# Pairwise bilinear products: PSUM fills signalled and freed by single banks instead of by slots of two

## The diff under test

The semaphore `freed` of a slot becomes two, one for each bank. TensorE awaits each bank's own semaphore just before its first write to that bank. VectorE and ScalarE empty a fill bank by bank, each after that bank's own `filled`, and raise that bank's `freed`; runs that crossed the middle of a fill are cut there. ScalarE's copy of turned x becomes two, one for each bank. Stores and GpSimd await bank 1.

```diff
@@ -72,6 +72,12 @@
     return out
 
 
+def banks(fill):
+
+    cuts = (fill * FILL, fill * FILL + BANK_PAIRS, (fill + 1) * FILL)
+    return list(zip(cuts, cuts[1:]))
+
+
 def ring_runs(tile, lo, hi):
 
 
@@ -127,7 +133,8 @@
         ident_ready = sem("ident_ready")
 
         filled = [sem(f"filled{h}") for h in range(2)]
-        freed = [sem(f"freed{s}") for s in range(SLOTS)]
+
+        freed = [[sem(f"freed{s}_{h}") for h in range(2)] for s in range(SLOTS)]
         multiplied = sem("multiplied")
         stored = [sem(f"stored{r}") for r in range(RING)]
         block = ctx.enter_context(nc.Block())
@@ -155,7 +162,7 @@
             def store(tile, c):
                 last = ((c + 1) * CHUNK - 1) // FILL
                 by_vector = PLACE["products", tile, max(n for n in range(last + 1) if n not in TO_SCALAR)]
-                sp.wait_ge(freed[by_vector % SLOTS], by_vector // SLOTS + 1)
+                sp.wait_ge(freed[by_vector % SLOTS][1], by_vector // SLOTS + 1)
                 sp.wait_ge(multiplied, tile * len(TO_SCALAR) + sum(n <= last for n in TO_SCALAR))
                 r = (tile * STORES + c) % RING
                 sp.dma_start(y[tile, c, :, :], in_ring(r * CHUNK, CHUNK)).then_inc(stored[r], 16)
@@ -179,18 +186,20 @@
 
         @block.tensor
         def _(pe):
-            def transposes(slot, buf, part):
+            def transposes(slot, buf, part, uses):
                 lo, hi = part
                 for at, e in enumerate(range(lo, hi)):
                     for h in range(2):
                         rows = slice(h * D, (h + 1) * D)
                         to = h * PIECE + at * D
+                        if at == 0:
+                            wait_for_freed(slot, h, uses)
                         turn = nc.tensor.transpose(psum[:, slot, to:to + D], x_sb[rows, buf, e * D:(e + 2) * D],
                                                    ident[rows, rows])
                         if e == hi - 1:
                             turn.then_inc(filled[h], 1)
 
-            def multiply(slot, fill):
+            def multiply(slot, fill, uses):
                 halves = [runs(fill * FILL + h * BANK_PAIRS, fill * FILL + (h + 1) * BANK_PAIRS, BANK_PAIRS)
                           for h in range(2)]
                 for together in zip_longest(*halves):
@@ -199,40 +208,37 @@
                             continue
                         lo, hi = run
                         rows = slice(h * D, (h + 1) * D)
+                        if lo % BANK_PAIRS == 0:
+                            wait_for_freed(slot, h, uses)
                         col = (fill * BANK_PAIRS + lo % BANK_PAIRS) * D
                         product = nc.tensor.matmul(in_psum(slot, lo, hi), x_t[rows, LEFT[lo] + 1 - h, :],
                                                    w_sb[rows, col:col + (hi - lo) * D], start=True, stop=True)
                         if hi % BANK_PAIRS == 0:
                             product.then_inc(filled[h], 1)
 
-            seen = [0] * SLOTS
-
-            def wait_for_freed(slot, times):
-                if times > seen[slot]:
-                    seen[slot] = times
-                    pe.wait_ge(freed[slot], times)
+            seen = [[0, 0] for _ in range(SLOTS)]
+
+            def wait_for_freed(slot, half, times):
+                if times > seen[slot][half]:
+                    seen[slot][half] = times
+                    pe.wait_ge(freed[slot][half], times)
 
             pe.wait_ge(ident_ready, 1)
             pe.wait_ge(x_padded, 1)
             for n, (kind, tile, which) in enumerate(ORDER):
                 slot = n % SLOTS
-                wait_for_freed(slot, n // SLOTS)
                 if kind == "products":
                     if tile == 0 and which in W_GROUPS:
                         pe.wait_ge(w_loaded[W_GROUPS.index(which)], 16)
                     for part in parts_for(tile, which):
-                        wait_for_freed(part % SLOTS, part // SLOTS + 1)
-                    multiply(slot, which)
+                        wait_for_freed(part % SLOTS, 1, part // SLOTS + 1)
+                    multiply(slot, which, n // SLOTS)
                 else:
                     if tile == 0 and which[0] == 0:
                         pe.wait_ge(x_head_loaded, 16)
                     elif which[0] == (16 if tile == 0 else 0):
                         pe.wait_ge(x_loaded[tile % X_BUFS], 16 * (tile // X_BUFS + 1))
-                    transposes(slot, tile % X_BUFS, which)
-
-        def wait_for_fill(engine, n):
-            for h in range(2):
-                engine.wait_ge(filled[h], n + 1)
+                    transposes(slot, tile % X_BUFS, which, n // SLOTS)
 
         def wait_for_ring(engine, tile, fill, waited):
             for c in range(fill * FILL // CHUNK, ((fill + 1) * FILL - 1) // CHUNK + 1):
@@ -247,16 +253,20 @@
             for n, (kind, tile, which) in enumerate(ORDER):
                 if kind == "turn":
                     lo, hi = which
-                    wait_for_fill(act, n)
-                    turned = psum[:, n % SLOTS, :].rearrange("p (h e b) -> p e h b", h=2, b=D)
-                    nc.scalar.copy(x_t[:, lo:hi, :].rearrange("p e (h b) -> p e h b", h=2),
-                                   turned[:, 0:hi - lo, :, :]).then_inc(freed[n % SLOTS], 1)
+
+                    act.wait_ge(filled[0], n + 1)
+                    act.wait_ge(filled[1], n + 1)
+                    turned = psum[:, n % SLOTS, :].rearrange("p (h e b) -> p h e b", h=2, b=D)
+                    for h in range(2):
+                        nc.scalar.copy(x_t[:, lo:hi, h * D:(h + 1) * D],
+                                       turned[:, h, 0:hi - lo, :]).then_inc(freed[n % SLOTS][h], 1)
                 elif which in TO_SCALAR:
-                    wait_for_fill(act, n)
                     wait_for_ring(act, tile, which, waited)
-                    for lo, hi, at in ring_runs(tile, which * FILL, (which + 1) * FILL):
-                        last = nc.scalar.copy(in_ring(at, hi - lo), in_psum(n % SLOTS, lo, hi))
-                    last.then_inc(freed[n % SLOTS], 1)
+                    for h, (first, end) in enumerate(banks(which)):
+                        act.wait_ge(filled[h], n + 1)
+                        for lo, hi, at in ring_runs(tile, first, end):
+                            last = nc.scalar.copy(in_ring(at, hi - lo), in_psum(n % SLOTS, lo, hi))
+                        last.then_inc(freed[n % SLOTS][h], 1)
 
         @block.vector
         def _(dve):
@@ -268,13 +278,15 @@
                     dve.wait_ge(x_head_loaded, 16)
                 if tile == 0 and which == 1:
                     dve.wait_ge(x_loaded[0], 16)
-                wait_for_fill(dve, n)
                 wait_for_ring(dve, tile, which, waited)
-                for first, end, at in ring_runs(tile, which * FILL, (which + 1) * FILL):
-                    for lo, hi in runs(first, end, PAIRS):
-                        last = nc.vector.tensor_tensor(in_ring(at + lo - first, hi - lo), in_psum(n % SLOTS, lo, hi),
-                                                       right_factors(tile, lo, hi), ALU.mult)
-                last.then_inc(freed[n % SLOTS], 1)
+                for h, bank in enumerate(banks(which)):
+                    dve.wait_ge(filled[h], n + 1)
+                    for first, end, at in ring_runs(tile, *bank):
+                        for lo, hi in runs(first, end, PAIRS):
+                            last = nc.vector.tensor_tensor(in_ring(at + lo - first, hi - lo),
+                                                           in_psum(n % SLOTS, lo, hi),
+                                                           right_factors(tile, lo, hi), ALU.mult)
+                    last.then_inc(freed[n % SLOTS][h], 1)
 
         @block.gpsimd
         def _(pool):
@@ -287,7 +299,7 @@
             for tile in range(TILES):
                 for fill in TO_SCALAR:
                     n = PLACE["products", tile, fill]
-                    pool.wait_ge(freed[n % SLOTS], n // SLOTS + 1)
+                    pool.wait_ge(freed[n % SLOTS][1], n // SLOTS + 1)
                     for first, end, at in ring_runs(tile, fill * FILL, (fill + 1) * FILL):
                         for lo, hi in runs(first, end, PAIRS):
                             here = in_ring(at + lo - first, hi - lo)
```

## The program it belongs to

```python
B, F, D = 2048, 32, 64                   # inputs [2048, 32, 64]
P = F * (F - 1) // 2                     # 496 pairs, W [496, 64, 64]
idx_i, idx_j = np.triu_indices(F, k=1)
vi, vj = inputs[:, idx_i, :], inputs[:, idx_j, :]
y = jnp.einsum('bpd,pde->bpe', vi, W) * vj    # [2048, 496, 64], 260 MB
```

## Baseline

| what | value |
|---|---|
| median of 3 runs | 688.44 us (688.4 to 688.5) |
| the profiled execution | 688.38 us, span 686.4 us |
| busy: TensorE matmul, VectorE | 543.5 us (79%), 472.4 us (69%) |
| busy: GpSimd, ScalarE | 274.0 us (40%), 177.3 us (26%) |
| HBM read, written | 24.90 MB, 260.05 MB; 415 GB/s over the span |
| chain that ended last | DMA 69%, TensorE 13%, VectorE 10%, issue 3% |

### Profiler output for the unedited kernel

The page is one execution under the profiler, slowest core; times in us unless marked ns, Lnnn a source line. Parts: engine busy times, 40 slices in busy tenths (PEclk is TensorE's granted clock), DMA queues, the critical chain, the costliest instruction groups (busy, mean ns, idle before and its releaser), DMA issues.

```text
span 686.4 us, 9780 instructions
## 1 busy us (share of the span) xinstructions
PE 543.5 (79%) x3904; PEld 366.7 (53%) x3904; DVE 472.4 (69%) x816; ACT 177.3 (26%) x192; POOL 274.0 (40%) x183
## 2 busy tenths in 40 slices
PE   5879888688887788698886988868888688888850
PEld 3655555556455555465553755545555555555530
DVE  2668777668757687487865788657787577778670
ACT  3222322132222223222322232222222223222210
POOL 1444534154442444334443344443434345343530
PEclk9999999899998999999999899989999899999995
DMA  8999999999999999999999999999999999999995
GB/s 348 434 432 429 432 429 422 432 432 430 425 431 430 436 421 393 435 430 420 420 388 423 434 414 420 390 441 416 439 418 393 425 432 415 420 414 417 414 418 248
DMA packets 12860, 285.56 MB, mean 416 GB/s; under 512 B 1424, under 2 KB 1424, under 8 KB 1936
## 3 DMA queue, kind: packets, MB, share of 16 engines
q1 hardware_dynamic: 12816, 284.96, 98.1%
HBM read 24.90 MB, written 260.05 MB: 415 GB/s over the span
## 4 chain that ended last, share of the span: by engine, by line
DMA 69%; PE 13%; DVE 10%; issue 3%; ACT 1%; POOL 1%; DVEq 0%; ACTq 0%; SPq 0%
DMA y<-ring 69%; PE psum L203 12%; DVE ring L275 10%; PE psum L188 1%; POOL ring L294 1%; DMA x_sb<-x 1%; ACT ring L258 0%; ACT x_t L252 0%; ACT L252 0%; DVEq L242 0%; DVEq L235 0%; DVEq L98 0%; ACTq L235 0%; SPq L159 0%
## 5 line engine op out<-in xcount | busy, mean ns | idle before, releaser
L203 PE MATMUL psum<-w_sb,x_t 64*128 64x512 f32 (+7 forms) x2880 | 518.3, 497 | 111.5 <-DVE ring L275 106.9
L275 DVE TENSOR_TENSOR ring<-psum,x_sb 128x1024 f32<-128x1024 f32 (+15 forms) x816 | 472.4, 651 | 194.1 <-DMA y<-ring 137.0
L203 PEld LDWEIGHTS psum<-w_sb,x_t 64*128 64x128 f32 x2880 | 319.2, 198 | 256.5 <-DVE ring L275 165.4
L294 POOL TENSOR_TENSOR ring<-ring,x_sb 128x1024 f32<-128x1024 f32 (+5 forms) x176 | 273.1, 1567 | 386.8 <-ACT ring L258 386.8
L258 ACT COPY ring<-psum 128x1024 f32<-128x1024 f32 x112 | 113.4, 1013 | 426.2 <-PE psum L203 309.4
L252 ACT COPY x_t<-psum 128x768 f32<-128x768 f32 (+1 forms) x79 | 67.4, 854 | 48.5 <-PE psum L188 48.5
L188 PEld LDWEIGHTS psum<-ident,x_sb 64*128 64x128 f32 x1024 | 55.1, 148 | 40.2 <-issue 21.2
L188 PE MATMUL psum<-ident,x_sb 64*128 64x64 f32 x1024 | 53.6, 234 | 8.5 <-DMA x_sb<-x 8.5
L252 ACT ACT_TABLE_LOAD x1 | 1.3, 1283 | 6.6 <-PE psum L188 6.6
L281 POOL MEMSET ident<- 128x128 f32 x1 | 0.2, 205 | 0.3 <-POOLq L308 0.3
L282 POOL MEMSET x_sb<- 128x256 f32 x1 | 0.3, 317 | 0.0
## 6 DMA issues: line engine op xcount, KB each, us to landing
y<-ring SPq DMA_DIRECT2D x64, 3968.0 KB, 18.2
x_sb<-x SPq DMA_DIRECT2D x15, 1024.0 KB, 23.4
w_sb<-w SPq DMA_DIRECT2D x4, 1024.0 KB, 12.6
w_sb<-w SPq DMA_DIRECT2D x2, 1280.0 KB, 20.6
w_sb<-w SPq DMA_DIRECT2D x1, 768.0 KB, 7.7
x_sb<-x SPq DMA_DIRECT2D x1, 544.0 KB, 4.5
w_sb<-w SPq DMA_DIRECT2D x1, 512.0 KB, 5.6
x_sb<-x SPq DMA_DIRECT2D x1, 480.0 KB, 6.3
```

The lines of the kernel that those rows point to most:

```text
L203: product = nc.tensor.matmul(in_psum(slot, lo, hi), x_t[rows, LEFT[lo] + 1 - h, :], w_sb[rows, col:col + (hi - lo) * D], start=True, stop= ...
L275: last = nc.vector.tensor_tensor(in_ring(at + lo - first, hi - lo), in_psum(n % SLOTS, lo, hi), right_factors(tile, lo, hi), ALU.mult)
L294: last = nc.gpsimd.tensor_tensor(here, here, right_factors(tile, lo, hi), ALU.mult)
```

## Expected

The prediction took the kernel to be bound by its output traffic on the DMA queue. 688.4 us plus 0.9 us at the end, less a tenth or two for earlier starts, gave 689.2 us, range 687.0 to 693.0.

## Timing with the edit

Run time stayed within half a per cent, up by 0.14%.

The changed kernel takes 689.49 us (median of 22 runs, 689.22 to 689.68), the kernel before 688.50 us (22 runs, 688.14 to 689.03): a ratio of 1.0014, 95% interval 1.0008 to 1.002. So it is slower by 1.0 us, by 0.5 to 1.4 us with the interval.

The account below looks back on a forecast made before the run.

Parts of the forecast that it names:

- The kernel is bound by its own stores, and what TensorE gains lies in their shadow: Whole kernel: store and load queue fills 98.1% of sixteen DMA engines' span; shorter TensorE waits for freed slots stay hidden.
- the small gain that was expected: TensorE's waits: a bank comes back half a fill earlier, about 0.6 us, mostly lost because both banks fill nearly together.
- Some 360 runs are cut in two, at 151 ns each, 54 us of VectorE: VectorE runs across a fill's middle: splitting adds about 54 us, mostly hidden in 137.0 us of waiting for stores.
- The further work isn't hidden at the end: After VectorE's last wait for a store: six or seven split fills delay the last store, adding about 0.9 us.
- SyncE's wait of 9.7 us at the end: Kernel's end: taken as the last store landing 9.7 us after issue, with no other transfer to hide behind.
- The strongest way to a clearly slower end: Each tile's last chunk: VectorE takes 9.8 us against a store's 9.7, leaving the queue dry at boundaries; about 694 us.

## Review

### Why the prediction came out at the right time for the wrong reason

Forecast were 689.2 us, in a range of 687.0 to 693.0; measured were 689.49. The direction and the size of the loss were right, but by luck: the step that was to bring the loss brought none.

*The kernel is bound by its own stores, and what TensorE gains lies in their shadow.* Right. TensorE's waits for VectorE fell from 106.9 to 68.5 us, more than the small gain that was expected, and bought nothing; the DMA queue stayed at 98% of its engines' span.

*Some 360 runs are cut in two, at 151 ns each, 54 us of VectorE.* The count was right (363). The price was mis-sized: VectorE's busy time rose from 472.4 to 492.5 us, 55 ns a cut. The 151 ns came from the mean durations of recorded instructions (2 x 684 ns less 1217 ns), and records of neighbours overlap: the durations of the products before add up to 532 us, in 472 us of busy time. The Trainium skill, on the page Perfetto Trace Analysis (Optimizing Scalar/DVE Operations), says that a profiled instruction's latency is about twice the engine's own overhead, because the part in which the write is acknowledged overlaps with the next instruction. This trace agrees in direction; here 151 ns by the records are 2.7 times the 55 ns of busy time.

*The further work isn't hidden at the end: 0.9 us of VectorE ahead of the last store move the end by 0.9 us.* This is the step that failed. With VectorE's products cut in the last of the 16 tiles alone, VectorE's last stretch was the same 9.30 us as with the whole change, 0.38 us more than the 8.92 before and not 0.9, and the kernel took 688.56 us beside 688.52: +0.04 us. The prediction had read SyncE's wait of 9.7 us at the end as the time of the last store with the queue to itself. That wait ended when the store ahead of it landed; a second one, for the last store, follows it:

```profile
SPq L98 <- DMA y<-ring: 9.3, 1, 9.3
```

So the last store landed 19.4 us after it went out (666.6 and 686.0 us). When it goes out, all 16 DMA engines still have packets of the store ahead, one of them until 676.1 us. This one has work for longer than VectorE is late, and it alone is still busy after 680.1 us (a DMA share of 0.05).

*The strongest way to a clearly slower end, a queue run dry at tile boundaries (694 us).* It didn't come: the stretch at 600 us had a DMA share of 0.78 before and 0.94 after.

The main cause of the loss is the 575 semaphore updates and 183 instructions that the change adds, through one slow DMA engine. This engine sends its store packets in 1.222 us where the median of all is 1.175. It is the last to finish each store but the first few, and followed packet by packet it has no gap, so each delay of it goes straight to the end. What delays it was measured one thing at a time:

- Each further instruction costs about 2 ns. The change's cuts without its signals, 554 instructions more on VectorE and ScalarE, cost 1.18 us (2.1 ns each). Two kernels left VectorE, ScalarE and TensorE as they were: 784 tiny memsets on GpSimd cost 1.43 us (1.8 ns each), 1121 waits on GpSimd for a semaphore long raised cost 2.12 us (1.9 ns each).
- Each further semaphore update costs about 1 ns. With 1314 more on TensorE instructions that were there already, awaited by nobody, the kernel took 1.36 us more.

For the change itself, 183 x 1.9 + 575 x 1.0 ns are 0.9 us of the 1.0 measured (interval 0.5 to 1.4). The same prices give 1.4 us for raising one semaphore a fill in place of two, which took away 451 instructions and 575 updates and saved 1.58 us. The single prices are rough, as each of these times has an interval some 1.2 to 1.6 us wide; that three runs agree on the first, and that both sums come out, is what supports them.

What exactly lengthens this engine's packets is open. The Trainium skill, on the page Runtime: NRT & Kernel Launch (Instruction fetch mechanics), says that engines fetch their instructions by DMA in blocks of 16 KiB for 256 instructions. The trace agrees with its 30 packets of 16 KiB on a queue of that kind; on a second such queue they are of 8 KiB, 14 in the kernel before and 23 with 1121 instructions more. But these packets aren't what delays the slow engine. From the sixth store to the 62nd its stores follow one another at 9.6 to 9.9 us (14.5 to 14.8 where a load of x lies between). In each of the eight kernels a single one takes 10.3 us, and there one packet of 8 KiB, 0.31 us long, lies among its packets, at 315 to 317 us, however many instructions the kernel has; a second one would show in the same way. What else loads it the trace doesn't list. One candidate is the recording itself: an instruction is recorded with a start and an end, an update with one time, and 1.9 and 1.0 ns stand in about that ratio. This isn't shown: each timed run lists a span from its records, so no run here tells what the kernels would take without recording.

### What to carry to other kernels

In a kernel bound by DMA, find out which of the 16 engines finishes last, from the DMA share at the end of the span (1/16 means one engine alone), before you reckon with the queue as a whole: a late last store costs nothing as long as the slowest engine has a backlog. Then every instruction has a small price, here 2 ns, even on an engine that has time to spare, and every semaphore update, here 1 ns; both were measured in recorded runs. So finer signalling must earn more than the instructions and updates that it adds; here the opposite edit, one signal a fill in place of two, was the faster kernel, at 686.94 us. The cost of cutting an instruction is read from the engine's busy time (55 ns here), not from the mean durations of its records (151 ns). And an edit's count of added updates is read from the trace: one call of the program can be two instructions, of which one signals.

### What the runs showed of the hardware that was not expected

One DMA engine of the sixteen is slower than the others by 4% while compute runs (1.222 us for 31,744 bytes against 1.175) and as fast as they are once it has ended (1.175 to 1.177 us in the last two stores). The Trainium skill, on the page DMA: Bandwidth & Descriptors (Latency and other measured facts), names two engines that are usually slower in traces and takes, as a best guess, descriptor rings written by software for the reason; here all stores and loads are on the hardware's dynamic queue (12,816 packets), and one engine lags nevertheless. Which engine it is by number, the trace doesn't tell.

Waits that were met long ago aren't free: 1121 of them on GpSimd, which was busy 40% of the span, cost 2.12 us. GpSimd's own busy time didn't change (274.0 and 273.7 us); the cost, 1.9 ns each, came at the DMA engine that set the kernel's end.
